# Four PSUM banks instead of two for the last eight heads' turned scores in the causal layer

### What is the reference?

```python
scores = jnp.einsum('bhqd,bhkd->bhqk', Q, K) / np.sqrt(D_HEAD)
scores = jnp.where(causal, scores, -jnp.inf)
attn = jax.nn.softmax(scores, axis=-1)
ctx = jnp.einsum('bhqk,bhkd->bhqd', attn, V)
attn_out = ctx @ Wo + bo
x1 = x + attn_out
h2 = layernorm(x1, gamma2, beta2)
ff = jax.nn.gelu(h2 @ W1 + b1, approximate=False) @ W2 + b2
return x + g * (x1 + ff - x)
```

### What was edited?

Chunks 0, 1, 4, 5, 8, 9, ... of the late heads stay in the two banks of `psE`; chunks 2, 3, 6, 7, ... go to the two banks of `psS`. From chunk 4 on PE waits for the exponential of chunk n - 4 instead of n - 2. Chunk 2 also waits until DVE has read all plain scores of the phase (`s_drained`). As chunks 22 and 23 lie in `psS`, the first two plain scores of the next phase wait for their exponentials; in X phases the condition reads "b and s < 2", which takes in X0 too, where there is no Y phase ahead.

```diff
+FREED = LAG * CHUNKS
...
+        def e_bank(n, k):
+
+            k -= FREED
+            return psE[:, n % 2, :] if k < 0 or k % 4 < 2 else psS[:, k % 4 - 2, :]
+
...
-                act.activation(prob1[:, h % KEEP, lo:hi], psE[:, n % 2, 0:hi - lo], ACT.Exp).then_inc(e_done, 1)
+                act.activation(prob1[:, h % KEEP, lo:hi], e_bank(n, CHUNKS * h + p)[:, 0:hi - lo], ACT.Exp).then_inc(e_done, 1)
...
+                if b and s < 2:
+                    pe.wait_ge(e_done, e_no(0, b, 0) - 1 + s)
...
+                if b == B - 1 and h == 0 and t < 2:
+                    pe.wait_ge(e_done, e_no(1, b, 0) - 1 + t)
...
-                pe.wait_ge(e_done, n - 1)
+                k = CHUNKS * h + p - FREED
+                if k < 4:
+                    pe.wait_ge(e_done, n - 1 if k < 2 else n - k)
+                else:
+                    pe.wait_ge(e_done, n - 3)
+                if k == 2:
+                    pe.wait_ge(s_drained, s_no(1, b, STEPS))
...
-                    mm = pe.matmul(psE[:, n % 2, lo:lo + w], k6[0:SHIFT, h, kt * P:(kt + 1) * P], q6[0:SHIFT, h, kt * P:S],
+                    mm = pe.matmul(e_bank(n, CHUNKS * h + p)[:, lo:lo + w], k6[0:SHIFT, h, kt * P:(kt + 1) * P], q6[0:SHIFT, h, kt * P:S],
```

### What did one profiled run look like?

One profiled execution on the slowest core, in us unless ns is written; L12 is line 12 of the kernel. 1 busy time (PEld: TensorE's weight loads), 2 busy tenths in 40 slices (PEclk: granted clock), 3 DMA queues, 4 the chain that ended last, 5 costly groups with the idle time before them and its releaser, 6 DMA issues.

```text
span 1002.4 us, 14648 instructions
## 1 busy us (share of the span) xinstructions
PE 824.2 (82%) x4830; PEld 492.6 (49%) x4830; DVE 611.7 (61%) x1693; ACT 497.8 (50%) x879; POOL 417.0 (42%) x422
## 2 busy tenths in 40 slices
PE   3577888789866877898998887888999897699768
PEld 1254456447532433566645533566556363446235
DVE  5899875675757824657847843666846654536121
ACT  1167786656712355666732445667742335044421
POOL 3946459655302129486402228486601113022320
PEclk9879999999995897999998997999999999889879
DMA  8476777434550024356551035455421115100000
GB/s 252 123 235 193 225 266 200 137 105 135 151 168 1 1 64 137 116 170 199 182 155 43 2 98 145 124 170 189 150 73 43 43 44 147 43 1 2 22 1 21
DMA packets 84154, 114.70 MB, mean 114 GB/s; under 512 B 9800, under 2 KB 49516, under 8 KB 84080
## 3 DMA queue, kind: packets, MB, share of 16 engines
q1 hardware_dynamic: 84080, 113.77, 37.6%
HBM read 86.28 MB, written 2.10 MB: 88 GB/s over the span
## 4 chain that ended last, share of the span: by engine, by line
PE 60%; DVE 21%; issue 8%; ACT 8%; POOL 2%; SPq 1%; DMA 0%; DVEq 0%; ACTq 0%; POOLq 0%
PE psD L905 11%; PE psD L917 11%; PE psE L937 6%; PE psC L981 5%; PE psC L950 4%; PE psD L877 4%; DVE tiles L1340 4%; PE psS L929 4%; PE psD L893 3%; PE psS L959 3%; PE psE L969 3%; PE psD L884 2%; ACT prob L678 2%; ACT prob L690 2%; DVE junk L1355 2%
## 5 line engine op out<-in xcount | busy, mean ns | idle before, releaser
L554 POOL TENSOR_TENSOR tiles<-tiles,mask_neg 128x512 f32<-128x512 f32 x240 | 281.9, 1204 | 89.0 <-DMA tiles<-in_fside_Bx16xSxS 71.0
L1340 DVE CUSTOM_DVE_ANT_0 tiles<-psS,tiles 128x512 f32<-128x512 f32 x256 | 174.1, 688 | 136.2 <-PE psS L929 102.1
L669 ACT ACTIVATE tiles<-tiles,rmax 128x512 f32<-128x512 f32 x224 | 161.6, 722 | 75.7 <-DVE rmax L1340 74.6
L678 ACT ACTIVATE prob<-psE 128x512 f32<-128x512 f32 x256 | 150.9, 595 | 96.8 <-PE psE L937 88.5
L1355 DVE CUSTOM_DVE_ANT_0 junk<-psS,later 128x128 bf16<-128x128 f32 (+3 forms) x256 | 121.0, 489 | 121.3 <-PE psS L959 120.5
L937 PE MATMUL psE<-ident,tiles 128*128 128x128 f32 x1024 | 161.5, 281 | 8.3 <-ACT prob L678 6.8
L937 PEld LDWEIGHTS psE<-ident,tiles 128*128 128x128 f32 x1024 | 129.1, 145 | 64.2 <-ACT prob L678 27.1
L690 ACT ACTIVATE prob<-psE 128x512 f32<-128x512 f32 (+1 forms) x192 | 95.5, 526 | 118.2 <-PE psE L969 117.3
L905 PE MATMUL psD<-hT,w 128*128 128x512 f32 x256 | 132.8, 630 | 17.5 <-DVE work L1281 13.6
L593 POOL TENSOR_SCALAR_AFFINE_SELECT prob<-prob 128x256 f32<-128x256 f32 x128 | 53.3, 440 | 220.8 <-ACT prob L690 220.8
L917 PE MATMUL psD<-w,work 128*128 128x256 f32 x512 | 134.0, 387 | 5.8 <-ACT hT L721 4.8
(11 more groups left out here) (112 smaller groups left out, 953.6 us busy)
## 6 DMA issues: line engine op xcount, KB each, us to landing
tiles<-in_fside_Bx16xSxS SPq DMA_DIRECT2D x256, 256.0 KB, 2.7
q<-work SPq DMA_DIRECT2D x96, 128.0 KB, 2.7
k<-work SPq DMA_DIRECT2D x96, 128.0 KB, 2.4
w<-in_L_cond_W SPq DMA_DIRECT2D x12, 1024.0 KB, 5.5
res<-in_x SPq DMA_DIRECT2D x4, 512.0 KB, 5.6
out<-x SPq DMA_DIRECT2D x4, 512.0 KB, 5.0
mask_u<-in_mask_Bx1xSxS_bk SPq DMA_DIRECT2D x4, 256.0 KB, 3.1
q<-mT SPq DMA_DIRECT2D x48, 4.0 KB, 1.7
```

The lines of the kernel that those rows point to most:

```text
L554: pool.tensor_tensor(tile(b, s), tile(b, s), mask_neg[:, tile_of(s)[1], :], ALU.add).then_inc(masked_p, 1)
L669: act.activation(tile(b, s), tile(b, s), ACT.Identity, scale=-1.0, bias=rmax[0][:, s:s + 1]).then_inc(shifted_a, 1)
L678: act.activation(prob0[:, part_no % 2, j, :, s % 2 * P:(s % 2 + 1) * P], psE[:, e_no(0, b, s) % 2, :].rearrange("p (k q) -> p k q", k=T), ...
L1340: dve.tensor_tensor_reduce(tile(b, s), psS[:, n % 2, :], tile(b, s), 1.0, -3e38, ALU.add, ALU.max, rmax[0][:, s:s + 1]).then_inc(s_drained, 1)
```

### How fast was the old version?

| what | value |
|---|---|
| three runs | 1004.47, 996.39, 1002.51 us, median 1002.51 us |
| profiled execution | 1004.48 us |
| its span, first to last instruction | 1002.4 us |
| mean granted TensorE clock | 0.931 of full |
| PE busy / ACT busy / DVE busy / POOL busy | 824.2 / 497.8 / 611.7 / 417.0 us |
| ACT exponentials of layer 1 (L690) | 192, 95.5 us |
| PE matmuls of turned scores (L969) | 256, 65.5 us busy, 19.1 us idle just before them |

### Did it help?

New time over old: 0.9944, so faster.

The changed kernel takes 996.61 us (median of 20 runs, 989.11 to 1008.54), the kernel before, timed beside it, 1002.1 us (20 runs, 996.39 to 1011.3). The ratio is 0.9944, with a 95% interval from 0.9924 to 0.9963: about half a per cent faster, within the one per cent to which I had given 0.70, and 1.4 us above the predicted 995.2. The profiled execution took 999.34 us with a span of 997.4, against 1004.48 and 1002.4; I had worked out 997.2 for it.

A forecast was written before the change was run, and what follows sets the result against it. Taken as a PE chain with exchanges, PE and ACT waiting for each other, no engine full. Median 1002.5 minus 5.7 us of waits (Y0 2.35, Y1 1.9, Y2 0.1, Y3 1.35) and 1.6 of clock gave 995.2; range 987 to 1003.

The forecast's parts named there:

- Third part: Chunks 15 to 23 of the late heads: from 5.16 to 4.42 us, gain 0.75 each in Y0, Y1 and Y3.
- Second part: Chunks 3 to 14, to second values batch: gain 1.30 us in Y0 and Y3, 0.75 in Y1, 0 in Y2.
- the cover of the maxima's rows: Y0's chunk 12: rows land at 364.1, PE wants them at 364.8; cover 0.7 us, each later microsecond would cost one.
- First part: Chunks 0 to 2, up to the first batch: Y0 gains 0.3 us, Y1 0.4, Y2 0, Y3 loses 0.7.
- Y2: Late heads of phase Y2: norm and projections hold the second part, 0; whole phase gains 0.1 us (0 to 0.3).
- The borders: First two plain scores of the next phase, waiting for exponentials 22 and 23: cost taken as 0, bound +1.1 us.
- The clock: PE's clock in the values batches: one slow second batch returns to full clock, 1.6 us saved (bounds 0 and 6.4).
- The clock holds: Rival: all second batches of Y0, Y1, Y3 and Y3's last at full clock; 990.4 us; chance 0.23.
- The waits only change their name: Rival: diagonals, maxima's rows and DVE's last maximum take up what the banks give; 1000 to 1002.5 us; chance 0.12.
- The clock falls earlier: Rival: PE idles in one piece, first batches run at half clock; 1003.2 us (1004.8 with Y2's second batch); chance 0.05.

The follow-up runs named there:

- kernel 2: The change with four banks for chunks 15 to 23 only, two banks for chunks 0 to 14; ratio 1.0016 against the kernel before, 1004.13 us.
- kernel 1: The change put back to two banks with its added waits kept; ratio 1.0011 against the kernel before, 1003.33 us.
- kernel 3: The change with the banks of psS used from chunk 4 on, chunks 2 and 3 in the old banks; ratio 0.9967, 998.21 us.
- kernels 3, 4 and 9: 3 and 4 have their own lines; 9 is the change unaltered, measured once more on another chip: ratio 0.988 against the kernel before, 991.83 us.
- kernel 10: The kernel before, with two banks, and the values batches one head later in PE's order; ratio 0.9984, 1002.45 us.
- kernel 5: The change with the first and second values batches, and the turns behind them, one head later in PE's order; ratio 0.9886, 989.76 us.
- kernel 4: The change with each turned-score matmul from chunk 3 on issued twice in Y0, Y1 and Y3; ratio 0.9925, 993.5 us.
- kernels 5 to 8: 5 and 8 have their own lines; 6 joins the edits of kernel 4 and kernel 5, ratio 0.9848; 7 adds ten unread matmuls at X1 and X2, 0.9897.
- kernel 8: Kernel 5 with the banks of psS starting two chunks later, from chunk 4 on, in Y3 alone; ratio 0.9886, 993.63 us.

### Why was the prediction right in the sum, point by point?

The nearness of 996.61 to 995.2 is in part luck. The forecast ratio was 0.993; the same kernel measured 0.9944 and, on another chip, 0.988, so that the agreement lies inside what two measurements differ by. Below, the waits' miss of -0.7 us and another 0.8 from outside the changed part offset some of the clock's +3.7.

**Third part.** Forecast 4.42 us from the pitch of the exponentials, measured 4.37 in all four phases, and in kernel 2 with nothing else changed. Right.

**Second part.** Forecast 1.30 in Y0 and Y3 with POOL's diagonal of head 11 as the next bound, measured 1.19 and 1.18 (7.77 to 6.58 and 6.59), and the releaser of the batch is POOL. Y1 forecast 0.75, measured 8.44 to 7.69; the projection behind chunk 5, as the earlier trace rows, starts 0.34 us after exponential 3 where it was 0.77, a gain of 0.43 for the 0.45 that I had put on it; here too POOL's diagonal is now what the batch waits for (0.82 us). Right, and kernel 1 shows that it is the banks. No weight load in Y0's window waited for a DMA: the cover of the maxima's rows held.

**First part.** Y0 forecast 0.3, measured 0.33; Y1 0.4 and 0.36; Y3 -0.7 and -0.75, which kernel 1 has without the banks and kernel 3 undoes. Right.

**Y2.** The step "In Y2 norm and projections of the next sequence hold this part: 0", was mis-sized. Timeline of PE after, the transposes ahead of these projections:

```profile
825.86 1.30 PE L869 MATMUL psD<-ident,xh 128*128 128x128 f32 x8
```

They start 6.56 us after chunk 0 where they started 7.43 after it; chunks ahead of them in PE's queue no longer stand for banks, so the chain of norm and projections itself begins earlier. 0.60 of that is left at the second batch, in kernels 3, 4 and 9 too. The end of Y2 hangs on the key DMAs as forecast: SP begins to issue them 21.0 us after chunk 0 where it was 21.6, but their six issues don't always take as long (SP's queue, the change in its first and in its second profile):

```profile
840.30 3.83 SPq L415 DMA_DIRECT2D k<-work  x6
...
831.63 4.58 SPq L415 DMA_DIRECT2D k<-work  x6
```

With the first the stretch went from 27.65 to 26.96 us, a gain of 0.69 for the 0.1 that I had; with the second it takes 27.66, and nothing is left. The kernels with a third part of 4.37 us lie between 26.9 and 28.9. So the gain in the projections is shown; in these two profiles it reached the end of the phase only with the short issues.

**The borders.** Forecast 0, and nothing speaks against it. At X0 the second plain score comes 0.85 us behind the first where it was 0.22, but the third 1.28 where it was 1.30. Behind Y0 the first plain scores waited 1.06 us for an exponential, until 379.96, while the chain that ended last runs on POOL (chain, as the earlier trace rows):

```profile
380.92 2.31 POOL x L568
383.23 2.23 POOL tiles L560 x2
```

**The clock.** This is the step that failed. I had argued that PE does the same matmuls in less time, "so the fall may come later than the batch", and took one of three second batches back to full clock: -1.6 us. Measured: none of the three (4.50, 4.05, 4.02 us against 3.95, 4.06, 4.05), and Y0's first batch at half clock. Together 4.50 - 3.95 + 3.93 - 2.36 = 2.1 us lost in Y0, where I had counted a gain. Without it Y0 would have gained 0.35 + 2.1 = 2.5 (forecast 2.35). Y1 gained 1.93 (1.9) and Y3 1.27 (1.35). So in this profile the waits gave 2.5 + 1.9 + 0.7 + 1.3 = 6.4 where I had 5.7, and the clock took 2.1 where I gave it 1.6. The two misses, -0.7 and +3.7, make +3.0; the pieces outside gave back 0.8, and the 2.2 that are left are the profiled time's miss (999.34 against 997.2) to a tenth.

The split holds in the other profiles. With what the first and second batches take beyond 2.36 us subtracted, the four stretches come to 106.4 us before, 107.4 with the waits alone (kernel 1), 100.1 and 101.0 in the two profiles of the change, 105.1 with the later order alone (kernel 10) and 99.3 with both (kernel 5). That each microsecond of a long batch passes on is an assumption, good to some tenths. By it the banks are worth 5.4 to 6.3 us whatever the clock did.

What the argument missed is where the won time goes. From chunk 3 to the second batch the part got shorter, but PE gets the time in *one* piece, the 0.8 us that it stands for POOL right ahead of the batch. In the 4.5 us ahead of Y0's second batch it is busy hardly more than it was (windows of before, the change, kernel 4 and kernel 5):

```profile
363.10:367.60 4.50, 2.11 (x12) 1.09 (x12) 0.39 (x1) 3.12 (x8) 1.54 (x4) 1.00 0.64 171
366.00:370.50 4.50, 2.19 (x14) 1.04 (x12) 0.68 (x2) 3.86 (x9) 2.26 (x6) 0.91 0.44 119
361.50:366.00 4.50, 2.98 (x20) 1.70 (x20) 0.47 (x2) 3.50 (x10) 1.94 (x6) 1.00 0.51 137
360.40:364.90 4.50, 3.08 (x20) 1.77 (x20) 0.68 (x2) 4.01 (x11) 1.53 (x4) 1.00 0.73 195
```

What is shown is that, with the four banks unchanged, more matmuls or another order ahead of the second batch go with the full clock there: three of three in kernel 4, and all twelve of Y0, Y1 and Y3 in kernels 5 to 8. With neither edit, be it with two banks or with four, it was three of eighteen (two in kernel 1, one in kernel 3). That the single stand causes the fall is not shown: kernel 3 has it in Y0 (0.83 us) and kernel 4 too (0.71), with batches of 2.36 us behind it, and in kernel 3 PE was busy 2.09 of the last 4.5 us, no more than with the change. What tells kernel 3's 2.36 from the change's 4.50 stays open. Y0's first batch is not explained either: it was long in seven of the twelve profiles, among them kernel 8 with the later order.

**The rivals.** "The clock holds" is what kernel 5 does in the late heads, not the change. "The waits only change their name" is true for one wait in Y0, Y1 and Y3, that for POOL, which was in the sum for Y0 and Y3. "The clock falls earlier" showed in one first batch, that of Y0, in both profiles of the change; but kernels 1, 2 and 10 have it too, with two banks up to there, so that the change brings it is not shown. The Trainium skill, "TensorE: Matmul & The Clock Gate", section "A second HAM failure mode: psum-queue depth-cycling", describes a kernel that cycles through PSUM banks, in which PE is idle for moments between its groups and the clock swings. The traces agree that the level swings between batches (2.36 and 4.50 us for the same 32 matmuls), but not that the banks alone bring it: kernel 5 cycles through the same four and holds 1.00 in all four windows. Nor did four banks make the short waits more frequent: those of weight loads for an exponential in Y0's window fell from 14 to 7. That section speaks of short idles, and the rival as I priced it of one in one piece.

### What carries over to other kernels?

When two engines hand work back and forth through two banks behind an in-order queue, count what each bank wait holds up *behind* it in that queue; that gave the gain of more banks here to about a tenth of a microsecond in each part but Y2's, where it missed 0.6, and the next releaser by name. Then ask what the engine does with the time that it wins: if it arrives early at another wait, try to move the work that waits one step later in the order. Here the second batches held the full clock in all four profiles with both edits, and the four stretches took 99.3 and 101.2 us in kernels 5 and 8, against 107.1 and 107.7 with the banks alone and 110.7 with the order alone. A step that another chain seems to hold may itself stand behind a bank wait, as Y2's transposes did.

### What did the runs show that I had not expected?

The start of Y0's late heads lay between 350.4 and 360.1 us in the profiles, twelve of them, in which the change, profiled twice, had 358.6 and 350.4. That scatter is larger than the effect, and it arises ahead of the changed part; the times within the stretches repeat to some hundredths of a microsecond where no clock fall or DMA is in them.

The same values batch of 32 matmuls took 2.36 us or anything from 3.1 to 4.5, and in kernel 1 a first batch of 3.7 to 3.8 us was followed by a second one of 2.36 in Y0 and in Y3, while with the change both of Y0's were long. Kernels 5 and 8 differ in Y3 alone, and Y0's first batch took 2.36 us in the one and 3.79 in the other. The length is thus no property of a batch's place in the program alone.
